# The last waits for additions to the output, on SyncE instead of GpSimd

### What is the reference?

```python
h = _layernorm(x) * (1 + ca) + sa
x = x + ga * (tanh(h @ B.T) @ C.T + D * h)        # first half
h = _layernorm(x) * (1 + cb) + sb
mult, sel = _route(h @ gate_w.T)                  # two of E = 8 experts for each of 2048 rows
combine = jnp.einsum('tk,tke->te', mult, jax.nn.one_hot(sel, E))
act = silu(h @ w1[e].T) * (h @ w3[e].T)           # each expert e, I = 512
y = act @ w2[e].T
x = x + gb * sum_e(y * combine)                   # second half
```

### What does the change do?

Three waits leave the end of GpSimd's list and stand at the end of SyncE's. The waits for the extra tiles, under the condition, stay on GpSimd. No transfer, no operation and no semaphore count changes.

```diff
@@ sync
             sp.wait_ge(combine_ready, 2)
             store_combine(1, BATCH, comb_stored)
+            for s in plan[-1].tiles:
+                sp.wait_ge(y_added[s % YRING], 16 * (s // YRING + 1))
@@ gpsimd
                     add_back(u.tiles[0])
                 landed(more[-1].tiles[0])
-            for s in plan[-1].tiles:
-                landed(s)
```

### What did one profiled run look like?

How to read it: one execution, slowest core, us unless ns; L and a number is a source line. 1 busy time by engine, 2 the same in 40 slices (tenths; PEclk the granted TensorE clock), 3 DMA queues, 4 the chain that set the end, 5 groups by cost and what they waited for, 6 DMA issues and landing times.

```text
span 266.1 us, 3669 instructions
## 1 busy us (share of the span) xinstructions
PE 250.4 (94%) x1306; PEld 185.2 (70%) x1306; DVE 113.3 (43%) x392; ACT 77.0 (29%) x149; POOL 104.9 (39%) x93
## 2 busy tenths in 40 slices
PE   6999999999999999999999999999999999999920
PEld 2467768999899997567667577676586685676710
DVE  2599889999898442122212122122131222122210
ACT  4264777573422230221120221301221202211000
POOL 1112428501153556507707428508247325062060
PEclk9999999999999999999999999999999999999975
DMA  6997999999924365504713606605416406033050
GB/s 231 358 419 256 376 416 414 370 388 404 321 46 50 60 142 117 124 0 46 156 40 39 140 2 77 162 0 59 123 19 112 109 1 102 0 37 42 0 67 0
DMA packets 22477, 38.74 MB, mean 146 GB/s; under 512 B 4276, under 2 KB 17972, under 8 KB 21304
## 3 DMA queue, kind: packets, MB, share of 16 engines
q0 software_dynamic: 7808, 13.23, 27.0%
q1 hardware_dynamic: 14648, 25.25, 25.7%
HBM read 26.85 MB, written 11.61 MB: 145 GB/s over the span
## 4 chain that ended last, share of the span: by engine, by line
PE 80%; DVE 6%; ACT 4%; POOL 2%; issue 2%; DMA 2%; SPq 0%; POOLq 0%; DVEq 0%; ACTq 0%
PE bank L904 37%; PE bank L929 18%; PE bank L941 5%; PE bank L748 3%; PE bank L891 3%; PE bank L916 3%; PE bank L726 2%; DMA wmod<-wmod_in 2%; PE bank L762 2%; POOL out L510 2%; PE bank L768 2%; PE bank L717 1%; PE bank L790 1%; DVE xhat_late L1239 1%; PE bank L734 1%
## 5 line engine op out<-in xcount | busy, mean ns | idle before, releaser
L904 PE MATMUL bank<-work,experts 128*128 128x128 f32 (+1 forms) x512 | 116.4, 381 | 0.0
L904 PEld LDWEIGHTS bank<-work,experts 128*128 128x128 f32 x512 | 77.1, 191 | 29.3 <-ACT work L660 0.3
L510 POOL DMA_INDIRECT out<-xhat_late,row_to x28 | 43.9, 1566 | 78.6 <-DVE xhat_late L1330 72.8
L929 PE MATMUL bank<-experts,x 128*128 128x256 f32 x192 | 42.8, 379 | 0.0
L929 PEld LDWEIGHTS bank<-experts,x 128*128 128x128 f32 x192 | 36.2, 190 | 5.6
L510 POOL DMA_INDIRECT out<-x,row_to x8 | 14.1, 1764 | 31.0 <-DVE x L1330 25.6
L681 ACT ACTIVATE first_slot_hots<-bank 128x384 f32<-128x384 f32 (+1 forms) x22 | 11.4, 520 | 50.6 <-PE bank L904 45.6
L681 ACT ACTIVATE stateT<-bank 128x384 f32<-128x384 f32 (+1 forms) x22 | 11.4, 520 | 50.3 <-PE bank L904 45.3
L1324 DVE TENSOR_TENSOR x<-stateT,bank 128x384 f32<-128x384 f32 x16 | 8.9, 554 | 35.5 <-PE bank L904 33.5
L1324 DVE TENSOR_TENSOR x<-first_slot_hots,bank 128x384 f32<-128x384 f32 x16 | 8.9, 555 | 34.9 <-PE bank L904 34.9
L498 POOL DMA_INDIRECT wmod<-h_gb_comb_rows,row_from x15 | 14.6, 972 | 4.6 <-issue 4.6
(11 more groups left out here) (185 smaller groups left out, 274.5 us busy)
## 6 DMA issues: line engine op xcount, KB each, us to landing
experts<-w_in SPq DMA_DIRECT2D x8, 1024.0 KB, 11.8
experts<-w_in SPq DMA_DIRECT2D x8, 512.0 KB, 11.8
out<-x SPq DMA_DIRECT2D x4, 512.0 KB, 11.5
h_gb_comb_rows<-mod_all SPq DMA_DIRECT2D x4, 512.0 KB, 17.4
wmod<-wmod_in SPq DMA_DIRECT2D x2, 768.0 KB, 5.5
mod_all<-mod_rows SPq DMA_DIRECT2D x1, 1536.0 KB, 6.9
x<-x_in SPq DMA_DIRECT2D x2, 512.0 KB, 5.2
x<-x_in SPq DMA_DIRECT2D x1, 1024.0 KB, 9.4
```

The costliest lines, as they stand in the source:

```text
L510: pool.indirect_dma_start(out, bass.IndirectOffsetOnAxis(ap=row_to[:, c:c + 1], axis=0), y_of_tile(s), None, compute_op=ALU.add)\
L904: last = pe.matmul(ps[st % 2][:, n * u.width:(n + 1) * u.width], w[:, c0:c0 + P], rowsT[u.number % 2][:, k * u.width:(k + 1) * u.width], s ...
L929: last = pe.matmul(y_ps[s % 2][:, 0:D], actT(u)[:, k * u.width + t * P:k * u.width + (t + 1) * P], w[:, c0:c0 + D], start=(k == 0), stop=( ...
```

### How fast was the old version?

| | before |
|---|---|
| time, median of 3 runs (lowest to highest) | 270.01 us (268.79 to 270.46) |
| the profiled execution's own time | 267.9 us |
| its span, first to last instruction | 266.1 us |
| TensorE matmul busy | 250.4 us (94% of the span) |
| VectorE, ScalarE, GpSimd busy | 113.3, 77.0, 104.9 us |
| last issue by SyncE | at 79.82 us of the span |
| mean granted TensorE clock | 0.982 |

### What happened to the run time?

Faster: a run takes 1.1% less time than it did.

| | before | after |
|---|---|---|
| time, median of 6 runs (lowest to highest) | 268.83 us (268.39 to 270.46) | 266.03 us (265.76 to 266.55) |
| ratio, with its 95% interval | | 0.9887 (0.9862 to 0.9913) |
| span of the profiled execution | 266.1 us | 264.7 us |
| the profiled execution's own time | 267.9 us | 266.55 us |

The kernel is faster by 1.1% (0.9 to 1.4%, that is 2.3 to 3.7 us); the medians differ by 268.83 - 266.03 = 2.8 us. The three runs known at the time of the prediction had a median of 270.01 us; with three more it is 268.83 us, since two of the six lie at 270 us and four between 268.4 and 268.9 us.

A forecast was written before the change was run, and what follows sets the result against it. The prediction took TensorE to bound the kernel to about 254 us, with the change acting only behind that. It summed 270.0 - 1.0 = 269.0 us, 0.4% less, with a range of 267.2 to 270.6 us.

The forecast's parts named there:

- one of two ways: After the last addition: either GpSimd's own work starts sooner, gaining at most 2.3 us, or a common meeting follows, gaining nothing.
- those 6.4 us: End of the span, from about 259.7 to 266.1 us, without recorded work on an engine or in a queue.
- that lead: GpSimd's end: freed from 257.41 us instead of 259.7 us, 2.3 us sooner, 0.9% of the time.
- its 1.0 us: Silent end of the span: GpSimd's own part there, taken as around 1 us and subtracted from 270.0 us.
- Within 1%: Whole kernel: the case of a time changed by no more than 1% either way, chance 0.81.
- Faster by over 1%: Whole kernel: the case needing more than the whole lead or a favourable draw, chance 0.15.
- The way to the other side: Kernel's end: GpSimd waits for its own transfers anyway, SyncE wakes later, adding some 0.7 us, 270.7 us; no separate chance.

### Why was the prediction wrong?

**What happened.** The time fell because GpSimd's closing drain, 5.95 us behind the last indirect additions, now runs beside the last landing instead of behind it. The engines meet at the exit of the block only when GpSimd has drained. Before, the drain could begin only when GpSimd's last wait was over, at 259.9 us, 2.5 us after the last addition had been issued (257.41 us). With the waits on SyncE it ends 5.95 us behind the issue (264.4 us, with the issue over at 258.47 us), and the landing at 260.7 us falls inside it. From the end of the last addition's issue to the end of the span it was 8.7 us before and 6.2 us after, and the time fell from 268.83 to 266.03 us. With SyncE's waits kept but GpSimd made to wait for SyncE, so that only the drain's start went back, the kernel took 268.55 us; the kernel before with one more drain put between its last addition and its waits took 266.27 us; and the kernel before without the closing drain took 262.95 us, beside 268.67 us with it.

**What was right.** The prediction placed the effect behind TensorE's work, in the stretch in which no engine and no queue is busy, and named the mechanism as one of two ways: if those 6.4 us begin with something that GpSimd has to do by itself, it would start sooner by the time from the end of its last issue to the landing. It gave that lead as 2.3 us. The rows of the block's exit give 259.9 - 257.41 = 2.5 us, because waking, a branch and the step to the drain come behind the landing. That landings, transfers and the order of the work stay as they are was right too.

**The term that was mis-sized.** The sum was 270.0 - 1.0 = 269.0 us, and of its 1.0 us the prediction said: "I take it that GpSimd has around 1 us of its own there". No row stood behind that 1 us; it is 5.95 us. The other 5.4 us of the quiet end were left by this to the engines' meeting or what comes after it, which takes 0.2 us (from 265.9 us to the end of the span at 266.1 us). As the drain is longer than the lead, the whole lead is gained and not a part of it: 2.5 us where 1.0 us had been put into the sum. The number was to be had from the trace of the kernel before: its source-line view has a GpSimd DRAIN of 5951 ns at 259.9 us. The profile's page, the chain and the windows leave such rows out as not busy, and the prediction rests on those alone.

**The base of the sum.** It subtracted from 270.01 us, the median of three runs of which two lay at 270 us; the median of six is 268.83 us. This draw was bad luck, and it is 1.2 us of the 3.0 us between the forecast of 269.0 us and the measured 266.03 us. The mis-sized term is 1.5 us of it, and 0.3 us is left, within the interval. The profiled execution had itself a time of 267.9 us, a sign that 270.01 us was high. With the drain's row and the better base the sum is 268.83 - 2.5 = 266.3 us.

**The chances.** "Within 1%" was held likely (0.81) since even the whole lead would be 0.9%. The whole lead did come, and 1.1% (0.9 to 1.4%) was measured, at the border of the two cases. Faster by over 1% had been given 0.15, because the whole lead was taken for the extreme rather than for the likeliest case.

**The way to the other side.** It was feared that GpSimd's leaving waits for its own outstanding transfers anyway, and that SyncE's later waking then adds 0.7 us. The 5.95 us don't begin with the landing: they ran from the end of the last addition's issue when the drain lay across the landing (257.3 + 7.17 = 264.4 us, landing at 260.7 us), and were 5.951 us as well when the drain began after it. Whether the drain would hold for a landing that comes later than its own end, no run shows. SyncE's waking cost nothing that could be seen.

**What stays open.** Why draining behind these additions takes 5.95 us, and whether the price depends on how many indirect transfers were issued or on indirect transfers at all, was not tried. Two things narrow it. A drain of GpSimd at the start of the program, ahead of any transfer, took 0.17 us in the kernel before:

```profile
L1519 POOLq DRAIN  x1: 171/171/171, 0.3 to 0.3; - x1
```

And the price is paid once: with an explicit drain ahead of the waits, that one held the sequencer for 7.165 us and the closing one took 49 ns.

### What carries over to other kernels?

When a kernel ends in a stretch with nothing busy, read the rows of the block's exit before sizing anything: the engine whose closing drain is long should come to it as early as it can, and the waits for the last landings belong on an engine that drains in nanoseconds. That gave 2.8 us here; an explicit drain put ahead of the waits on the same engine gave 2.4 us, the same within the noise. Where the waits for every landing stand in the kernel anyway, leaving GpSimd's closing drain out gave 5.7 us, twice as much as moving the waits; whether that drain guards anything else, no run shows. And a gain by overlap is the shorter of the two things that overlap: find both lengths, not only the lead.

### What did the runs show of the hardware?

GpSimd's drain behind its indirect additions took 5951 ns, twice to the nanosecond (before, and with GpSimd waiting for SyncE), while the drains of the other engines at the same place took 7 to 124 ns over all runs. A second drain on GpSimd with nothing issued between took 49 ns. The Trainium skill, in VectorE: DVE Perf Modes, section "The DRAIN you can't avoid", gives the drains that the runtime puts around a kernel as a constant of about 12 ns on all 5 engines; the drains here are those of the block's exit, and that figure doesn't carry over to them, least of all for GpSimd: the trace has 5951 ns.

With the waits on SyncE the drain's row began at 257.3 us while the same engine's addition ran on to 258.47 us, so the duration of such a row holds the wait for the engine's own running work too: of the 7167 ns, 1.2 us passed while the addition was being issued, and 5.95 us after it. With the explicit drain it was the same, 7165 ns across an issue that ended 1.2 us after the row's start. The row of an indirect addition, for its part, ends after 1.54 us though the data lands 3.8 us after its start. The Trainium skill, in Perfetto Trace Analysis, section "Summary: the profiler window per engine type", says that the window of a GpSimd-issued transfer leaves the actual data movement out; the trace agrees.
